# Cross-attention and feed-forward on one core: the weighted values in two visits of two head groups

## The chip, the cores and the metric

One core of a Trainium2 chip runs the whole program. Five engines work beside each other and meet only through semaphores: TensorE (PE in the profile, with its weight loads as PEld), VectorE (DVE), ScalarE (ACT), GpSimd (POOL) and SyncE (SP), which issues most transfers. The metric is the device time of one execution in microseconds (us).

## What is computed

```python
x = x + xattn(layernorm(x), ctx, ...)      # 16 heads of 32, 128 keys, softmax
x = x + ffn(layernorm(x), ...)             # sqrt((x @ cos(a))**2 + (x @ sin(b))**2)
```

x is 4 x 2048 x 512 in float32, the context 4 x 128 x 384. For each head the attention is softmax(q k^T / sqrt(32)) v, and then a 512 x 512 output projection with a bias. a and b are 512 x 512 angles, each a sum of two inputs.

## The kernel before

The 8192 rows of x are cut into 32 tiles of T = 256 rows (two halves of 128), and the tiles go round the four batches in turn, so that tile c belongs to batch c % 4. A step of the program handles four tiles at once, each in another stage. In step s, tile s is in attention and output projection, tile s+1 (`q_tile`) in its query projection and in the maxima of its scores, tile s+2 (`t1`) is loaded, normalised and transposed, tile s-1 (`ffn`) is in the feed-forward part, and tile s-2 (`done`) has its square root taken, is added up and stored. Four steps are written out ahead of a loop of seven turns with four steps each, and four behind it. In each step every engine has a fixed order of work, written out by hand, with a semaphore wait ahead of each piece that needs one. Nothing is reordered at run time, so an engine that waits holds all that stands behind it.

The attention of a tile has 16 heads, which are 8 pairs k and 4 head groups g (NG = 4, of HG = 4 heads). `pair_scores(k)` on TensorE (L904 to L914) makes the scores of two heads in PSUM bank k % 2 of `scores`. `exps(k)` on ScalarE (L524 to L527) takes their exponentials into `probs`, which has room for 4 pairs. `values(g)` on TensorE (L916 to L926) multiplies the probabilities of one head group by the values (part 0) and by a column of ones (part 1, the sums of the softmax). It is 16 matmul instructions that use 32 columns of the array each (`tile_position`), into bank g % 2 of `values_sums`. ScalarE makes the inverse of the sums through exp(-ln) in `log_sums(g)` (L532) and `inverse_sums(g)` (L537). VectorE then does one Newton round and the product in three instructions (L768, L772, L776), and splits the result in a high part (L755) and a low part (L759) for the output projection, which runs as three float32r products per weight tile (`product3`, L871). Of one head group the split comes between the instructions of the next one. `att_ready` counts the low parts, and `output_projection(0)` waits for four of them.

On TensorE a step runs so: scores of pairs 2 and 3 (those of pairs 0 and 1 were made at the end of the step before), values(0), pairs 4 and 5, values(1), query projection `q_group(0)`, pairs 6 and 7, values(2), values(3), `q_group` 1 to 3, then the output projection with the scores for the maxima (L975), the feed-forward products, and the transposes of the next inputs (L995). `q_group(0)` writes to PSUM bank 0 of `gen`. That bank was used for the first half of the transposes for the feed-forward input, so it waits until VectorE has taken the low part from there (L746, `xt2_ready`).

PSUM is full: `gen` has four banks, `scores` two and `values_sums` two. The banks 2 and 3 of `gen` serve the output projection, half of the feed-forward products, the transposed maxima and one half of the transposes.

GpSimd adds the square roots to the finished rows (L450 to L454, 2 instructions of 128 x 512) as soon as ScalarE has made them (L594, between two loads of its function table). SyncE waits for that addition, stores the rows (L356), and only then issues the twelve transfers that spread the next tile's queries over partitions (L365, `qstack`), and later the two for the negated maxima (L385). ScalarE's queue waits until the rows are stored, and issues the load of x for tile s+2 into the same buffer (L569). VectorE takes that tile's statistics (L717).

Of the kernel before, what the change touches and what calls it, by code (L numbers as in the profile page):

```python
# [17 lines left out]
ALU = mybir.AluOpType  # L18
# [5 lines left out]
P = 128  # L24
# [114 lines left out]
def xattn_ffn(nc, x, ctx_768, w_q, b_q, w_k, b_k, w_v, b_v, w_o, b_o, theta, phi, theta_noise, phi_noise, out):  # L139
    with ExitStack() as stack:  # L140
        def sb(name, shape, dt=F32):
            return stack.enter_context(nc.sbuf_tensor(name, shape, dt))
# [28 lines left out]
        xt2 = sb("xt2", [P, 2, FT, T], F32R)  # L171
        qt = sb("qt", [P, 2, NG, T], F32R)
        qstack = sb("qstack", [P, HG, NG, T], F32R)
        probs = sb("probs", [P, 4, 2, T])
        rden = sb("rden", [P, 2, T])
        att = sb("att", [P, 2, T])
        att_t = sb("att_t", [P, 2, FT, T], F32R)
# [9 lines left out]

        wk_in = v_sb[:].rearrange("p b d -> p (b d)")[:, 0:CT * D].rearrange("p (c d) -> p c d", c=CT)
        wv_in = (xres[:, 2, 0], xres[:, 2, 1], sq_imag)
        ctx_in = probs[:].rearrange("p a b n -> p (a b n)")[:, 0:NB * DC].rearrange("p (b c) -> p b c", b=NB)  # L190
        ctx_t = (xn[:, 1, 0], xn[:, 1, 1], rden[:].rearrange("p a t -> p (a t)"))
        bv_row = att[:].rearrange("p a t -> p (a t)")
        w_in = probs[:].rearrange("p a b n -> p (a b n)").rearrange("p (f d) -> p f d", f=FT)

        angle_in = [(squares[:, 0:2], xres[:, 3], xres[:, 1], xn[:, 1])[i] for i in ANGLE_BUFFER]

# [93 lines left out]
        def smax_bank(i):  # L290

            j = i % HG
            bank = (scores, values_sums)[j // 2][:, j % 2]
            return bank.rearrange("p a t -> p (a t)")

        block = stack.enter_context(nc.Block())

# [96 lines left out]
        def _(pool):  # L394
# [43 lines left out]
            def step(s):  # L438
                new, done = s + 2, s + -2

                def inverse_deviation(tile, part, stats_ready, vareps_ready, rstd_ready, xn_ready):

                    r = slice(SUB * part, SUB * (part + 1))
                    wait(pool, xn_ready, tile, 1, 0)
                    wait(pool, stats_ready, tile, 1, 1)
                    pool.tensor_tensor(vareps[:, r], meanvar[:, r, 1], eps[:, r], ALU.add).then_inc(vareps_ready, 1)  # L446
                    wait(pool, vareps_ready, tile, 1, 1)
                    pool.tensor_tensor(rstd[:, r], vareps[:, r], minus_half[:, r], ALU.pow).then_inc(rstd_ready, 1)  # L448

                if done.exists and not is_step(done, NT - 1):  # L450
                    wait(pool, root_ready, done, SUB, SUB)
                    for w in range(SUB):
                        pool.tensor_tensor(xres[:, done.batch, w], xres[:, done.batch, w], sq_real[:, w],  # L453
                                           ALU.add).then_inc(result_ready, 1)  # L454
                if is_step(s, FIRST):
                    add_noise(0)
                if new.exists:
                    inverse_deviation(new, 0, stats1_ready, vareps1_ready, rstd1_ready, xn1_ready)
                if is_step(s, FIRST + 1):
                    add_noise(5)  # L460
                if s.exists:
                    inverse_deviation(s, 1, stats2_ready, vareps2_ready, rstd2_ready, xn2_ready)
                if new.exists:

                    if is_step(s, FIRST):
                        add_noise(1)
                        pool.wait_ge(rows_loaded, 32)
                    wait(pool, xn1_ready, new, 1, 1)
                    for w in range(SUB):
                        last = pool.tensor_tensor(xres[:, new.batch, w], xres[:, new.batch, w], bo_row[:], ALU.add)  # L470
                    last.then_inc(xb_ready, 1)
                if is_step(s, FIRST):
                    add_noise(2)
                    add_noise(3)
                    add_noise(4)
                    reduce_angle(4, v_sb[:, NB - 1])
                if is_step(s, FIRST + 1):
                    pool.wait_ge(v_mm, NB)
                    for c in (6, 7):
                        add_noise(c)  # L480
                        reduce_angle(c, sq_imag)
# [4 lines left out]
        def _(act):  # L486
# [34 lines left out]
            def step(s):  # L521
                q_tile, t1, ffn, done = s + 1, s + 2, s + -1, s + -2

                def exps(tile, k):  # L524
                    wait(act, st_mm, tile, PAIRS, k + 1)
                    wait(act, pv_mm, tile, NG, k // 2 - 1)
                    act.activation(probs[:, k % 4], scores[:, k % 2], ACT.Exp, scale=SCALE).then_inc(exp_done, 1)  # L527

                def log_sums(g):
                    wait(act, pv_mm, s, NG, g + 1)  # L530
                    wait(act, att_done, s, NG, g - 1)
                    act.activation(rden[:, g % 2], values_sums[:, g % 2, 1], ACT.Ln).then_inc(logden_done, 1)  # L532

                def inverse_sums(g):

# [43 lines left out]
                if s.exists:  # L579
                    for k in range(2 if starts_early(s) else 0, 4):  # L580
                        exps(s, k)
                    for g in range(NG):
                        log_sums(g)
                        inverse_sums(g)
                        if g == 1:
                            last_x2_part()
                        if g + 2 < NG:
                            exps(s, 2 * g + 4)
                            exps(s, 2 * g + 5)
                else:  # L590
                    last_x2_part()
                if done.exists and not is_step(done, NT - 1):
# [63 lines left out]
        def _(dve):  # L656
# [34 lines left out]
            def step(s):  # L691
# [51 lines left out]
                def transposed_lo(tile, xt, banks, hi_done, ready, parts=(0, 1)):  # L743
                    for k in parts:
# [2 lines left out]
                                          xt[:, 0, 2 * k:2 * k + 2].rearrange("p f t -> p (f t)").bitcast(F32),  # L747
                                          ALU.subtract).then_inc(ready, 1)

                if s.exists:  # L750
                    wait(dve, wo_mm, s, SUB, 0)

                    def att_hi_part(g):
                        wait(dve, att_done, s, NG, g + 1)
                        dve.tensor_copy(att_t[:, 0, g], att[:, g % 2]).then_inc(att_hi, 1)  # L755

                    def att_lo_part(g):
                        wait(dve, att_hi, s, NG, g + 1)
                        dve.tensor_tensor(att_t[:, 1, g], att[:, g % 2], att_t[:, 0, g].bitcast(F32),  # L759
                                          ALU.subtract).then_inc(att_ready, 1)  # L760

                    for g in range(NG):


                        r, a = rden[:, g % 2], att[:, g % 2]
                        wait(dve, rden_ready, s, NG, g + 1)
                        wait(dve, att_ready, s, NG, g - 1)
                        dve.tensor_tensor(a, values_sums[:, g % 2, 1], r, ALU.mult).then_inc(newton_a, 1)  # L768
                        if g > 0:
                            att_hi_part(g - 1)  # L770
                        wait(dve, newton_a, s, NG, g + 1)
                        dve.scalar_tensor_tensor(r, a, 2.0, r, ALU.subtract, ALU.mult).then_inc(newton_b, 1)  # L772
                        if g > 0:
                            att_lo_part(g - 1)
                        wait(dve, newton_b, s, NG, g + 1)
                        dve.scalar_tensor_tensor(a, values_sums[:, g % 2, 0], -1.0, r, ALU.mult, ALU.mult).then_inc(att_done, 1)  # L776
                        if g == 1 and ffn.exists:
                            transposed_lo(ffn, xt2, TR2_BANK, xt2_hi, xt2_ready, (1,))
                    att_hi_part(NG - 1)
                    att_lo_part(NG - 1)  # L780
                elif ffn.exists:
                    transposed_lo(ffn, xt2, TR2_BANK, xt2_hi, xt2_ready, (1,))
                if is_step(s, FIRST + 1):
                    dve.wait_ge(rows_loaded, 32)
                    values_in(0)
# [80 lines left out]
        def _(pe):  # L866
# [34 lines left out]
            def step(s):  # L901
# [13 lines left out]

                def values(g):  # L916
                    wait(pe, exp_done, s, PAIRS, 2 * g + 2)
                    wait(pe, att_done, s, NG, g - 1)
                    for part in range(2):
                        for j in range(HG):  # L920
                            h = HG * g + j
                            last = pe.matmul(values_sums[HD * j:HD * (j + 1), g % 2, part],  # L922
                                             ones[:] if part else v_sb[:, s.batch, HD * h:HD * (h + 1)],
                                             probs[:, (2 * g + j // 2) % 4, j % 2], start=True, stop=True,
                                             tile_position=(0, HD * j))
                    last.then_inc(pv_mm, 1)  # L926

# [21 lines left out]
                if s.exists:  # L949
                    if not starts_early(s):  # L950
                        pair_scores(s, 0)
                        pair_scores(s, 1)
                    for g in range(NG):
                        if g == 2:
                            q_group(0)
                        if g + 1 < NG:
                            pair_scores(s, 2 * g + 2)
                            pair_scores(s, 2 * g + 3)
                        values(g)
                else:  # L960
                    if is_step(s, FIRST + 1):
                        v_product(0)
# [134 lines left out]
```

## Time and profile before

| what | us |
|---|---|
| median of 3 runs (lowest to highest) | 1174.19 (1172.42 to 1178.97) |
| the profiled execution | 1170.16 |
| its span, first to last instruction | 1168.2 |
| VectorE busy | 827.3 (71%) |
| ScalarE busy | 567.7 (49%) |
| GpSimd busy | 283.9 (24%) |
| TensorE's weight loads | 839.9 (72%) |
| mean granted clock of TensorE, share of full speed | 0.982 |

Busy time is the time in which an engine had an instruction under way. A row of the timeline gives the start and the length of a run of equal instructions, and in square brackets how long the engine sat idle before it and what ended that. Matmuls overlap, so the distance between the starts of two pieces says better what one of them takes than its own length does.

### The profile page before, as it was taken

To read this page: it belongs to the slowest core of one execution; us is meant where nothing else is said; L and a number is where in the kernel's file an instruction comes from. 1 tells how busy PE (TensorE), PEld (TensorE's weight loads), DVE (VectorE), ACT (ScalarE), POOL (GpSimd) and SP (SyncE) were. 2 spreads that over 40 slices of the span, in tenths; PEclk is the share of its full clock that TensorE was granted. 3 is DMA by queue.
4 is the path that set the end of the run, shared out by engine and by line. 5 is a ranking of instruction groups with operands and counts; after the bars stand their busy time and mean duration, and the time that the engine had idled before them with its cause. 6 is when DMAs were issued, how large, how long until landed. Compare 5 with 4: busy or idle time off the path is not lost.

```text
span 1168.2 us, 22990 instructions
## 1 busy us (share of the span) xinstructions
PE 1089.5 (93%) x8060; PEld 839.9 (72%) x8060; DVE 827.3 (71%) x1714; ACT 567.7 (49%) x1050; POOL 283.9 (24%) x306
## 2 busy tenths in 40 slices
PE   4777999998999899999999989999999999999997
PEld 2455777776777777776777767777777767777775
DVE  6986777776777777666777767777676767777653
ACT  3254444555554345554444555444455534555542
POOL 6482122212212211221221122122122212212211
PEclk9877999999999999999999999999999999999999
DMA  6941233331133333112333312333331133332110
GB/s 225 234 110 26 67 91 92 92 91 51 52 82 91 92 91 91 59 54 72 91 91 91 91 40 54 91 91 92 91 85 54 51 86 91 91 91 81 54 50 36
DMA packets 35544, 98.11 MB, mean 84 GB/s; under 512 B 9344, under 2 KB 10368, under 8 KB 35072
## 3 DMA queue, kind: packets, MB, share of 16 engines
q1 hardware_dynamic: 30992, 80.51, 25.0%
q10 hardware_dynamic: 4464, 16.25, 5.0%
q8 instruction: 76, 1.25, 0.5%
q14 instruction: 12, 0.10, 0.0%
HBM read 25.96 MB, written 16.78 MB: 37 GB/s over the span
## 4 chain that ended last, share of the span: by engine, by line
PE 75%; DVE 15%; issue 3%; ACT 3%; POOL 2%; DMA 1%; SPq 0%; POOLq 0%; ACTq 0%
PE gen L871 52%; PE values_sums L922 9%; PE scores L912 6%; DVE att_t L759 5%; PE gen L995 5%; PE scores L975 3%; DVE att L768 2%; DVE att_t L755 2%; DVE rden L772 2%; DVE att L776 1%; ACT rden L537 1%; ACT rden L532 1%; DMA qstack<-negmax 1%; DMA xres<-in_L_ffn_phi_noise_dram 1%; PE gen L1044 1%
## 5 line engine op out<-in xcount | busy, mean ns | idle before, releaser
L545 ACT ACTIVATE squares<-gen 128x512 f32<-128x512 f32 x128 | 76.6, 599 | 419.2 <-PE gen L871 416.4
L871 PE MATMUL gen<-wo,att_t 128*128 128x512 f32 x768 | 195.6, 403 | 17.3 <-DVE att_t L759 17.3
L871 PEld LDWEIGHTS gen<-xt,wq 128*128 128x128 f32 x1536 | 186.1, 189 | 26.9 <-issue 26.9
L871 PE MATMUL gen<-xt,wq 128*128 128x256 f32 x1536 | 199.3, 285 | 0.0
L871 PE MATMUL gen<-wsin,xt 128*128 128x512 f32 x768 | 196.2, 399 | 0.0
L871 PE MATMUL gen<-wcos,xt 128*128 128x512 f32 x768 | 193.1, 400 | 2.5 <-DVE xt L746 1.7
L453 POOL TENSOR_TENSOR xres<-xres,squares 128x512 f32<-128x512 f32 x62 | 83.9, 1374 | 414.6 <-ACT squares L594 414.6
L871 PEld LDWEIGHTS gen<-wo,att_t 128*128 128x128 f32 x768 | 139.4, 188 | 54.9 <-DVE att_t L759 15.6
L871 PEld LDWEIGHTS gen<-wcos,xt 128*128 128x128 f32 x768 | 141.6, 188 | 37.7 <-DVE xt L746 2.0
L871 PEld LDWEIGHTS gen<-wsin,xt 128*128 128x128 f32 x768 | 139.9, 188 | 30.3
L527 ACT ACTIVATE probs<-scores 128x512 f32<-128x512 f32 x256 | 138.9, 599 | 39.7 <-PE scores L912 39.4
L446 POOL TENSOR_TENSOR vareps<-meanvar,eps 128x2 f32<-128x2 f32 x64 | 21.7, 339 | 425.3 <-DVE meanvar L711 425.3
L768 DVE TENSOR_TENSOR att<-values_sums,rden 128x256 f32<-128x256 f32 x128 | 54.1, 422 | 99.9 <-ACT rden L537 98.5
L746 DVE TENSOR_TENSOR xt<-gen,xt 128x512 fp32r<-128x512 f32 x128 | 85.0, 685 | 50.1 <-ACT xt L556 50.0
L730 DVE TENSOR_REDUCE rowmax<-scores 128x4 f32<-128x512 f32 x128 | 81.9, 682 | 48.4 <-PE values_sums L975 48.4
L912 PE MATMUL scores<-qstack,kstack 97*128 97x256 f32 (+1 forms) x512 | 93.0, 305 | 22.6 <-issue 16.2
L912 PEld LDWEIGHTS scores<-qstack,kstack 97*128 97x128 f32 (+1 forms) x512 | 71.6, 195 | 39.2 <-issue 25.7
L699 DVE TENSOR_SCALAR xn<-xres,meanvar,rstd 128x512 f32<-128x512 f32 x128 | 71.9, 603 | 33.2 <-POOL rstd L448 33.2
L759 DVE TENSOR_TENSOR att_t<-att,att_t 128x256 fp32r<-128x256 f32 x128 | 87.6, 684 | 1.1
L922 PE MATMUL values_sums<-probs,v_sb 128*32 128x256 f32 x1024 | 83.1, 397 | 1.7 <-DVE att L776 1.2
L470 POOL TENSOR_TENSOR xres<-xres,bo_row 128x512 f32<-128x512 f32 x64 | 82.0, 1302 | 0.1
L730 DVE TENSOR_REDUCE rowmax<-values_sums 128x4 f32<-128x512 f32 x128 | 81.9, 681 | 0.0
(108 smaller groups left out, 1377.8 us busy)
## 6 DMA issues: line engine op xcount, KB each, us to landing
qstack<-qt SPq DMA_DIRECT2D x384, 128.0 KB, 4.1
xres<-in_x_dram ACTq DMA_DIRECT2D x31, 512.0 KB, 4.6
out_dram<-xres SPq DMA_DIRECT2D x31, 512.0 KB, 2.8
kstack<-att_t SPq DMA_DIRECT2D x8, 256.0 KB, 8.6
probs<-in_L_xattn_w_q_dram SPq DMA_DIRECT2D x1, 1024.0 KB, 5.8
probs<-in_L_xattn_w_o_dram SPq DMA_DIRECT2D x1, 1024.0 KB, 5.3
kstack<-xt SPq DMA_DIRECT2D x4, 256.0 KB, 11.5
probs<-in_ctx_dram SPq DMA_DIRECT2D x1, 768.0 KB, 4.7
```

Source lines behind the costliest of these rows:

```text
L453: pool.tensor_tensor(xres[:, done.batch, w], xres[:, done.batch, w], sq_real[:, w], ALU.add).then_inc(result_ready, 1)
L470: last = pool.tensor_tensor(xres[:, new.batch, w], xres[:, new.batch, w], bo_row[:], ALU.add)
L527: act.activation(probs[:, k % 4], scores[:, k % 2], ACT.Exp, scale=SCALE).then_inc(exp_done, 1)
L545: act.activation(sq_imag if u % 2 else sq_real[:, u // 2], gen[:, FFN_BANK[u], :], ACT.Square).then_inc(sq_done, 1)
L699: last = dve.tensor_scalar(xn[:, part, w], xres[:, tile.batch, w], meanvar[:, r, 0:1], rstd[:, r:r + 1], ALU.subtract, ALU.mult)
L730: dve.tensor_reduce(rowmax[:, w, NG * j:NG * (j + 1)], smax_bank(i).rearrange("p (g k) -> p g k", g=NG), AX.X, ALU.max).then_inc(max_ready, 1)
L746: dve.tensor_tensor(xt[:, 1, 2 * k:2 * k + 2].rearrange("p f t -> p (f t)"), gen[:, banks[k], :], xt[:, 0, 2 * k:2 * k + 2].rearrange("p f ...
L759: dve.tensor_tensor(att_t[:, 1, g], att[:, g % 2], att_t[:, 0, g].bitcast(F32), ALU.subtract).then_inc(att_ready, 1)
L768: dve.tensor_tensor(a, values_sums[:, g % 2, 1], r, ALU.mult).then_inc(newton_a, 1)
L871: last = pe.matmul(out_, left(a, f), right(b, f), start=(f == 0 and n == 0), stop=(f == FT - 1 and n == 2))
L912: last = pe.matmul(scores[:, k % 2, i], kstack[rows, j0 + i, g, tile.batch], qstack[rows, j0 + i, g], start=True, stop=True)
L922: last = pe.matmul(values_sums[HD * j:HD * (j + 1), g % 2, part], ones[:] if part else v_sb[:, s.batch, HD * h:HD * (h + 1)], probs[:, (2 ...
```

## The change

`probs` gets room for all eight pairs. TensorE's order becomes: pairs 2 and 3, `q_group(0)`, pairs 4 and 5, values(0), values(1), pairs 6 and 7, values(2), values(3), `q_group` 1 to 3. The values of the head groups 2 and 3 go to the banks 2 and 3 of `gen` and no longer back to `values_sums`. So they don't wait for VectorE to be done with groups 0 and 1, but for ScalarE's squares and for the low part of the second half of the transposes.

ScalarE's order becomes: exps of pairs 2 and 3, the high part of the second half of the transposes, pairs 4 and 5, logarithm and inverse of group 0, pairs 6 and 7, then logarithm and inverse of groups 1, 2 and 3. VectorE takes the low part of the second half of the transposes ahead of the four head groups, not behind group 1. GpSimd's addition of the finished rows waits in addition for `att_ready` of the tile in attention, that is until VectorE has written the last low part.

```diff
-        probs = sb("probs", [P, 4, 2, T])
+        probs = sb("probs", [P, PAIRS, 2, T])
...
+        def values_bank(g, part):
+            return values_sums[:, g, part] if g < 2 else gen[:, g, T * part:T * (part + 1)]
...
                 if done.exists and not is_step(done, NT - 1):
                     wait(pool, root_ready, done, SUB, SUB)
+                    wait(pool, att_ready, s, NG, NG)
...
                 def exps(tile, k):
                     wait(act, st_mm, tile, PAIRS, k + 1)
-                    wait(act, pv_mm, tile, NG, k // 2 - 1)
-                    act.activation(probs[:, k % 4], scores[:, k % 2], ACT.Exp, scale=SCALE).then_inc(exp_done, 1)
+                    wait(act, pv_mm, tile, NG, k // 2 - 3)
+                    act.activation(probs[:, k], scores[:, k % 2], ACT.Exp, scale=SCALE).then_inc(exp_done, 1)
...
-                    for g in range(NG):
+                    last_x2_part()
+                    exps(s, 4)
+                    exps(s, 5)
+                    log_sums(0)
+                    inverse_sums(0)
+                    exps(s, 6)
+                    exps(s, 7)
+                    for g in range(1, NG):
                         log_sums(g)
                         inverse_sums(g)
-                        if g == 1:
-                            last_x2_part()
-                        if g + 2 < NG:
-                            exps(s, 2 * g + 4)
-                            exps(s, 2 * g + 5)
...
+                if ffn.exists:
+                    transposed_lo(ffn, xt2, TR2_BANK, xt2_hi, xt2_ready, (1,))
                 if s.exists:
                     wait(dve, wo_mm, s, SUB, 0)
...
-                        if g == 1 and ffn.exists:
-                            transposed_lo(ffn, xt2, TR2_BANK, xt2_hi, xt2_ready, (1,))
...
                 def values(g):
                     wait(pe, exp_done, s, PAIRS, 2 * g + 2)
-                    wait(pe, att_done, s, NG, g - 1)
+                    if g < 2:
+                        wait(pe, att_done, s, NG, g - 1)
+                    elif g == 2:
+                        wait(pe, sq_done, s + -2, 2 * SUB, 2 * SUB)
+                    else:
+                        wait(pe, xt2_ready, ffn, 2, 2)
...
-                    for g in range(NG):
-                        if g == 2:
-                            q_group(0)
-                        if g + 1 < NG:
-                            pair_scores(s, 2 * g + 2)
-                            pair_scores(s, 2 * g + 3)
-                        values(g)
+                    pair_scores(s, 2)
+                    pair_scores(s, 3)
+                    q_group(0)
+                    pair_scores(s, 4)
+                    pair_scores(s, 5)
+                    values(0)
+                    values(1)
+                    pair_scores(s, 6)
+                    pair_scores(s, 7)
+                    values(2)
+                    values(3)
```

## Rows read from the trace of the kernel before

**Rows 1.** The page: busy time, and the chain that ended last by engine.
```profile
PE 1089.5 (93%) x8060; PEld 839.9 (72%) x8060; DVE 827.3 (71%) x1714; ACT 567.7 (49%) x1050; POOL 283.9 (24%) x306
PE 75%; DVE 15%; issue 3%; ACT 3%; POOL 2%; DMA 1%; SPq 0%; POOLq 0%; ACTq 0%
```

**Rows 2.** Busy time by window: length, engines' busy us, PE clock, DMA share, GB/s.
```profile
591.71:625.10 33.39, 32.86 (x250) 25.69 (x250) 24.56 (x52) 17.17 (x33) 7.30 (x9) 1.00 0.29 80
```

**Rows 3.** Waits of the whole trace: us in total, times, longest.
```profile
PE gen L871 <- DVE att_t L759: 17.3, 30, 1.3
```

**Rows 4.** Timeline of the step from 591.71, TensorE: start, length, instructions.
```profile
613.25 0.16 PEld L922 LDWEIGHTS values_sums<-probs,v_sb 128*32 128x32 f32 x8
...
614.25 0.53 PEld L912 LDWEIGHTS scores<-qstack,kstack 97*128 97x128 f32 x4 [0.41 <-ACT probs L527]
...
614.92 0.16 PEld L922 LDWEIGHTS values_sums<-probs,v_sb 128*32 128x32 f32 x8
...
615.92 1.47 PEld L871 LDWEIGHTS gen<-xt,wq 128*128 128x128 f32 x12 [0.41 <-issue]
...
617.32 0.55 PEld L912 LDWEIGHTS scores<-qstack,kstack 97*128 97x128 f32 x4
...
618.00 0.16 PEld L922 LDWEIGHTS values_sums<-probs,v_sb 128*32 128x32 f32 x8
...
619.08 0.16 PEld L922 LDWEIGHTS values_sums<-probs,v_sb 128*32 128x32 f32 x8 [0.50 <-DVE att L776]
...
620.09 4.54 PE L871 MATMUL gen<-xt,wq 128*128 128x256 f32 x36
...
625.14 3.06 PE L871 MATMUL gen<-wo,att_t 128*128 128x512 f32 x12 [0.51 <-DVE att_t L759]
```

**Rows 5.** The same step, ScalarE, VectorE and GpSimd.
```profile
613.25 0.68 DVE L746 TENSOR_TENSOR xt<-gen,xt 128x512 fp32r<-128x512 f32 x1
...
616.08 0.39 ACT L532 ACTIVATE rden<-values_sums 128x256 f32<-128x256 f32 x1
...
616.95 0.42 DVE L768 TENSOR_TENSOR att<-values_sums,rden 128x256 f32<-128x256 f32 x1 [0.36 <-ACT rden L537]
...
617.88 1.09 ACT L527 ACTIVATE probs<-scores 128x512 f32<-128x512 f32 x2 [0.47 <-PE scores L912]
...
620.00 0.42 DVE L768 TENSOR_TENSOR att<-values_sums,rden 128x256 f32<-128x256 f32 x1 [0.83 <-ACT rden L537]
...
621.55 0.41 DVE L768 TENSOR_TENSOR att<-values_sums,rden 128x256 f32<-128x256 f32 x1
...
623.52 2.71 POOL L453 TENSOR_TENSOR xres<-xres,squares 128x512 f32<-128x512 f32 x2 [12.81 <-ACT squares L594]
623.53 1.55 DVE L759 TENSOR_TENSOR att_t<-att,att_t 128x256 fp32r<-128x256 f32 x1
```

**Rows 6.** Timeline of the last tile's attention.
```profile
1129.74 0.64 PE L922 MATMUL values_sums<-probs,v_sb 128*32 128x256 f32 x8 [0.85 <-DVE att L776]
...
1133.74 0.43 DVE L759 TENSOR_TENSOR att_t<-att,att_t 128x256 fp32r<-128x256 f32 x1
```

**Rows 7.** Timeline behind 625.14: queues of SyncE and ScalarE, and VectorE.
```profile
627.09 7.57 SPq L365 DMA_DIRECT2D qstack<-qt  x12
...
629.47 0.34 ACTq L569 DMA_DIRECT2D xres<-in_x_dram  x1
...
636.27 1.27 DVE L717 BATCH_NORM_STATS2 stats<-xres 128x6 f32<-128x512 f32 x2
```

**Rows 8.** The page's DMA issues, and the waits of SyncE's queue.
```profile
xres<-in_x_dram ACTq DMA_DIRECT2D x31, 512.0 KB, 4.6
...
SPq L385 <- ACT negmax L626: 107.5, 31, 3.8
```

**Rows 9.** First tile's attention: head groups 2 and 3 on VectorE.
```profile
75.55 0.42 DVE L768 TENSOR_TENSOR att<-values_sums,rden 128x256 f32<-128x256 f32 x1 [0.79 <-ACT rden L537]
...
77.34 0.41 DVE L768 TENSOR_TENSOR att<-values_sums,rden 128x256 f32<-128x256 f32 x1
```

More of the change, by code:

```diff
@@ L189, in xattn_ffn @@
         wv_in = (xres[:, 2, 0], xres[:, 2, 1], sq_imag)
-        ctx_in = probs[:].rearrange("p a b n -> p (a b n)")[:, 0:NB * DC].rearrange("p (b c) -> p b c", b=NB)
+        ctx_in = probs[:, 0:4].rearrange("p a b n -> p (a b n)")[:, 0:NB * DC].rearrange("p (b c) -> p b c", b=NB)
         ctx_t = (xn[:, 1, 0], xn[:, 1, 1], rden[:].rearrange("p a t -> p (a t)"))
         bv_row = att[:].rearrange("p a t -> p (a t)")
-        w_in = probs[:].rearrange("p a b n -> p (a b n)").rearrange("p (f d) -> p f d", f=FT)
+        w_in = probs[:, 0:4].rearrange("p a b n -> p (a b n)").rearrange("p (f d) -> p f d", f=FT)
         angle_in = [(squares[:, 0:2], xres[:, 3], xres[:, 1], xn[:, 1])[i] for i in ANGLE_BUFFER]
@@ L531, in log_sums @@
                     wait(act, att_done, s, NG, g - 1)
-                    act.activation(rden[:, g % 2], values_sums[:, g % 2, 1], ACT.Ln).then_inc(logden_done, 1)
+                    act.activation(rden[:, g % 2], values_bank(g, 1), ACT.Ln).then_inc(logden_done, 1)
                 def inverse_sums(g):
@@ L767, in step @@
                         wait(dve, att_ready, s, NG, g - 1)
-                        dve.tensor_tensor(a, values_sums[:, g % 2, 1], r, ALU.mult).then_inc(newton_a, 1)
+                        dve.tensor_tensor(a, values_bank(g, 1), r, ALU.mult).then_inc(newton_a, 1)
                         if g > 0:
@@ L775, in step @@
                         wait(dve, newton_b, s, NG, g + 1)
-                        dve.scalar_tensor_tensor(a, values_sums[:, g % 2, 0], -1.0, r, ALU.mult, ALU.mult).then_inc(att_done, 1)
-                        if g == 1 and ffn.exists:
-                            transposed_lo(ffn, xt2, TR2_BANK, xt2_hi, xt2_ready, (1,))
+                        dve.scalar_tensor_tensor(a, values_bank(g, 0), -1.0, r, ALU.mult, ALU.mult).then_inc(att_done, 1)
                     att_hi_part(NG - 1)
                     att_lo_part(NG - 1)
-                elif ffn.exists:
-                    transposed_lo(ffn, xt2, TR2_BANK, xt2_hi, xt2_ready, (1,))
                 if is_step(s, FIRST + 1):
@@ L921, in values @@
                             h = HG * g + j
-                            last = pe.matmul(values_sums[HD * j:HD * (j + 1), g % 2, part],
+                            last = pe.matmul(values_bank(g, part)[HD * j:HD * (j + 1)],
                                              ones[:] if part else v_sb[:, s.batch, HD * h:HD * (h + 1)],
-                                             probs[:, (2 * g + j // 2) % 4, j % 2], start=True, stop=True,
+                                             probs[:, 2 * g + j // 2, j % 2], start=True, stop=True,
                                              tile_position=(0, HD * j))
```

## The prediction, made before the changed kernel was run

> **What bounds the kernel now.** I read the busy times and the chain first. TensorE is busy in 93% of the span, and three quarters of the chain that ended last are its own [rows 1]. Then I cut out one step of the loop by windows. From the start of one output projection to the next it takes 33.39 us, TensorE is busy in 32.86 of them, and its granted clock is 1.00, the upper level of 2.4 GHz [rows 2]. So 0.5 us of a step are free on TensorE. The table of waits says where: it waits 17.3 us in 30 times for the low part of the attention result, L759 [rows 3], which is 0.51 us ahead of `output_projection(0)` in the step that I follow [rows 4]. The last query products end at 620.09 + 4.54 = 624.63, the projection starts at 625.14, 0.06 us after L759 ends at 625.08 [rows 4, 5]. Elsewhere in the step TensorE goes from piece to piece. The step's length is therefore TensorE's stream, plus whatever the chain of exps, sums, logarithm and Newton rounds is late at its end. All my times below are in this step. What stands behind 625.14 is the same after the change, so the step grows by as much as 625.14 moves, unless something behind it gets late (below).
>
> **GpSimd's delayed addition.** The last L759 takes 1.55 us (623.53 to 625.08), while GpSimd's addition starts beside it at 623.52 [rows 5]. The last tile has the same instruction without the addition beside it: 0.43 us [rows 6]. So the two exclude each other, and the wait takes 1.12 us off that instruction.
> The Trainium skill, SBUF — State Buffer, section on SBUF's two separate sides, says that VectorE with two SBUF inputs and GpSimd share a port pair under an exclusive lock for the whole instruction; the trace agrees with 1.55 against 0.43 us. By that rule the delayed addition meets no victim at its new place, since VectorE's next instructions there read PSUM.
> This takes away what makes TensorE wait today, but no more than 0.51 us of it can be gained, as TensorE is ready at 624.63 only.
>
> **TensorE's new order.** I add up distances between the starts of weight loads. Pairs 2 and 3 stay where they are, and today values(0) follows at 613.25. In its place comes `q_group(0)`, which needs VectorE's low part L746 of the first half of the transposes. That runs from 613.25 to 613.93 [rows 5]. Today 2.67 us of other work (values(0), pairs 4 and 5, values(1), 613.25 to 615.92) hide it; that cover is gone. With the 0.06 us from above `q_group(0)` starts at 613.99, a new stall of 0.74 us. L746 can't come earlier, as its chain starts from the transposes that stand in front of the scores. Then: a query group up to the next load 1.40 (615.92 to 617.32), pairs 0.68 (617.32 to 618.00), values to values 1.08 (618.00 to 619.08), values to something else 1.00 (613.25 to 614.25) [rows 4]. So:
> - pairs 4 and 5 at 613.99 + 1.40 = 615.39
> - values(0) at 616.07, values(1) at 617.15
> - pairs 6 and 7 at 618.15
> - values(2) at 618.83, values(3) at 619.91
> - query groups 1 to 3 at 620.91 or 620.92, their end 4.54 later, at 625.45.
>
> The waits on the banks of `gen` cost nothing: the squares of the earlier tile were taken a step part ago, and the low part of the second half now is VectorE's first work, near 615. Exps 6 and 7 must be ready for values(3). In today's trace they start 0.56 us after their pairs' first load (617.32 to 617.88) and take 1.09 [rows 4, 5], so they run 618.71 to 619.80, just in time. TensorE thus ends its queries 0.82 us later than now (625.45 against 624.63). Even if VectorE were never late, the step would grow by 0.31 us.
> As for the visits themselves: three stretches of values become two. The rows show no price of a visit, as values followed by another kind take 1.00 us and values followed by values 1.08 [rows 4].
> The Trainium skill, TensorEngine Tiling (Array Packing), Key Properties, says that a change of tiling mode drains the engine, which speaks for fewer visits; the starts of the loads don't show it as a loss here. [...]
>
> **The late chain.** Head group 0 is finished early. Group 1 now has its logarithm behind exps 6 and 7, and this is what I expect to decide. A following ScalarE instruction starts about 0.09 us before the earlier one's end, so the logarithm starts at 619.71. From logarithm to the first Newton instruction it takes 616.95 - 616.08 = 0.87 us [rows 5]: L768 of group 1 starts at 620.58. Today group 1 is long done then, and group 2 starts at 620.00. One group occupies VectorE for 1.55 us (620.00 to 621.55), and groups 2 and 3 follow at that pace, as their logarithms are ready in time: group 3's must wait for group 1's product near 622.2 and for values(3) near 621.0, and its inverse is there before 623.68. From L768 of the last group to its L759 it is 623.53 - 621.55 = 1.98 us. So L759 starts at 620.58 + 2 x 1.55 + 1.98 = 625.66, takes 0.43, and the output projection starts at 625.66 + 0.43 + 0.06 = 626.15. Today it is 625.14. In short: + 0.58 for the later start, + 1.55 for one more round behind it, - 1.12 for the addition that is out of the way, which is **+ 1.01 us a step**. TensorE has two stalls, 0.74 ahead of `q_group(0)` and 0.70 ahead of the projection, for one of 0.51.
>
> **What moves behind it.** ScalarE's root with its two table loads now stands behind group 3's inverse, some 2 us later, and the first high parts of the queries come about 1 us later against the projection. The scores for the maxima start 3 us behind its start, so that is hidden; without that cover it would cost up to this 1 us. GpSimd's addition (2.71 us) starts at 626.1 instead of 623.52, which is 1.6 us later against the projection. SyncE stands behind it: the store, then twelve query transfers, today from 627.09 for 7.57 us, then the transfers of the maxima. There SyncE has a reserve: it waits 107.5 us in 31 times, 3.5 us each, for ScalarE's negated maxima [rows 7, 8]. Shifted by 1.6 it is still in time. The load of x follows the store on ScalarE's queue: 629.47 + 1.6 + 4.6 us to landing = 635.7 against VectorE's statistics at 636.27 [rows 7, 8], 0.6 us to spare. I take zero for all of it. The far end is the case that 1.6 us are not absorbed at all in a step, the near end nothing; no row shows a gain in it. The larger `probs` costs nothing in time.
>
> **The sum.** Tiles 2 to 30, 29 of them, have the addition beside them: 29 x 1.01 = 29.3 us. Tile 1 has no addition, and there only the distance counts that VectorE ends behind the queries, some 0.7 us. In the first tile VectorE's rounds are slower, 77.34 - 75.55 = 1.8 us [rows 9], and one more round stands at the end: + 1.8. In the last tile TensorE waited 0.85 us ahead of values(3) for VectorE [rows 6], a wait that the free banks remove: - 0.6. Together + 31.2 us. The profiled execution took 1170.16 us (its span is 1168.2), so it would take 1201.4; the median of the three runs is 4.0 us above it, at 1174.19, and by that it would be 1205.4. I predict 1204 us.
>
> **Rivals.**
> - *The forecast*, two stalls and 1 us a step: 1194 to 1214 us. Chance 0.72.
> - *The early stall is hidden.* If `q_group(0)` finds its bank free, all of the above comes 0.74 us earlier and the step grows by 0.27 us, TensorE then being ready at 624.71 and VectorE at 625.41: 29 x 0.27 + 2 = + 10 us, 1180 to 1190 us. For it: ScalarE and VectorE might order themselves a little better. Against it: L746 ends at 613.93 in a step where nothing ahead of it changed. Chance 0.12.
> - *Faster: TensorE's stream decides.* The mechanism is the drain between stretches of values. With each visit costing what the load is idle behind it, 0.41 us [rows 4], one visit less would take 0.41 off the stream, the final wait of 0.51 goes with GpSimd's wait, and the sum is up to - 0.92 a step, 27 us in all: 1147 us. It wins only when the late chain ends before 624.2, that is if the logarithm of group 1 did not stand behind exps 6 and 7, and if the stall ahead of `q_group(0)` is not there. Against it: 0.41 is there behind values followed by anything, 0.50 even between two values. Chance 0.05.
> - *A queue gets late.* If x lands over 0.6 us later than above, or the queries' transfers push the maxima's, the statistics or the first scores wait and the step grows by up to another 1 us: 1214 to 1235 us. For it: the addition now holds the store. Against it: the 3.5 us of reserve. Chance 0.09.
> - *The wait doesn't free VectorE.* If L759 keeps its 1.55 us, 29 x 1.12 = 32 us come on top: 1237 us. Against it speaks the 0.43 of the last tile. Chance 0.02.
>
> **Numbers.** Measurement tells about 0.5% of this kernel, 5.9 us, from no change. Faster by more than that: the third rival, 0.05. Within: the low end of the second one when the late chain is also shorter, 0.04. Slower: 0.91. The range of 1187 to 1218 us takes in the forecast, the upper part of the second rival and the lower part of the fourth; it leaves out less than 2 in 10.
>
> **What will show it.** In the changed trace of a step: TensorE idle ahead of the query products, released by L746, for 0.7 us in some 30 times; TensorE idle ahead of the output projection, released by L759, for 0.7 us; L759 at 0.43 us in the last group too; GpSimd's addition starting right behind the last L759; and 34.4 us from one output projection to the next. The forecast is wrong if there is no wait ahead of `q_group(0)`, if the projection waits for nothing, if group 1's first Newton instruction doesn't stand some 0.9 us behind the end of exps 7, or if statistics or first scores wait for a transfer.

## The result and the profile after

The changed kernel takes 1201.73 us (median of 4 runs, 1199.25 to 1204.21), the kernel before 1174.49 us beside it. The ratio is 1.0227 with a 95% interval of 1.019 to 1.0263. The prediction said 1204 us, in a range of 1187 to 1218. The profiled execution has a span of 1200.4 us against 1168.2, so 32.2 us are to be found in the trace; 31.2 were forecast. The sum came out well, its parts less so.

The page's busy times, and the chain that ended last, as in [rows 1]:

```profile
PE 1095.3 (91%) x8060; PEld 853.4 (71%) x8060; DVE 796.5 (66%) x1714; ACT 566.8 (47%) x1050; POOL 278.6 (23%) x306
PE 68%; DVE 17%; issue 6%; ACT 5%; POOL 2%; DMA 2%; ACTq 0%; SPq 0%; DVEq 0%; POOLq 0%
```

VectorE works 31 us less, since it is no longer held up by GpSimd, and has a larger share of the chain all the same (17% against 15%): less work, later in the step. One step by windows, as in [rows 2], and the waits, as in [rows 3]:

```profile
576.96:611.22 34.26, 32.72 (x250) 25.80 (x250) 23.45 (x52) 17.07 (x33) 7.18 (x8) 1.00 0.28 78
...
PE gen L874 <- DVE att_t L768: 27.5, 31, 5.2
PE gen L874 <- DVE xt L753: 19.7, 24, 1.7
PE scores L915 <- issue: 16.0, 6, 2.9
ACT rden L537 <- DVE att L783: 34.5, 32, 1.8
```

The step has grown from 33.39 to 34.26 us at an unchanged clock of 1.00. TensorE now waits in two places: 27.5 us in 31 times ahead of the output projection and 19.7 us in 24 times ahead of the first query products, the two stalls of the forecast (which had some 30 times for the query products). The row with 6 times belongs to the returns of the loop (below).

The timeline of the step from 576.96 us shows them in place. It starts at the scores of pairs 2 and 3, whose load is at 597.76. In the kernel before, in the step of [rows 4], it is this row:

```profile
612.57 0.54 PEld L912 LDWEIGHTS scores<-qstack,kstack 97*128 97x128 f32 x4
```

And after:

```profile
597.76 0.54 PEld L915 LDWEIGHTS scores<-qstack,kstack 97*128 97x128 f32 x4
...
598.51 0.69 DVE L753 TENSOR_TENSOR xt<-gen,xt 128x512 fp32r<-128x512 f32 x1
599.32 1.50 PEld L874 LDWEIGHTS gen<-xt,wq 128*128 128x128 f32 x12 [1.02 <-issue]
599.35 1.68 PE L874 MATMUL gen<-xt,wq 128*128 128x256 f32 x12 [0.84 <-DVE xt L753]
...
600.74 0.56 PEld L915 LDWEIGHTS scores<-qstack,kstack 97*128 97x128 f32 x4
...
601.43 0.16 PEld L930 LDWEIGHTS values_sums<-probs,v_sb 128*32 128x32 f32 x8
...
602.10 0.35 PEld L930 LDWEIGHTS values_sums<-probs,v_sb 128*32 128x32 f32 x8
...
603.29 0.53 PEld L915 LDWEIGHTS scores<-qstack,kstack 97*128 97x128 f32 x4 [0.41 <-issue]
...
603.84 1.08 ACT L532 ACTIVATE probs<-scores 128x512 f32<-128x512 f32 x2 [0.44 <-PE scores L915]
...
603.96 0.16 PEld L930 LDWEIGHTS gen<-probs,v_sb 128*32 128x32 f32 x8
...
604.81 0.39 ACT L537 ACTIVATE rden<-values_sums 128x256 f32<-128x256 f32 x1
...
604.97 0.16 PEld L930 LDWEIGHTS gen<-probs,v_sb 128*32 128x32 f32 x8 [0.42 <-ACT probs L532]
...
605.68 0.42 DVE L775 TENSOR_TENSOR att<-values_sums,rden 128x256 f32<-128x256 f32 x1 [0.90 <-ACT rden L542]
...
605.98 4.54 PE L874 MATMUL gen<-xt,wq 128*128 128x256 f32 x36
...
610.74 0.43 DVE L768 TENSOR_TENSOR att_t<-att,att_t 128x256 fp32r<-128x256 f32 x1
611.22 3.06 PE L874 MATMUL gen<-wo,att_t 128*128 128x512 f32 x12 [0.70 <-DVE att_t L768]
611.25 2.54 POOL L458 TENSOR_TENSOR xres<-xres,squares 128x512 f32<-128x512 f32 x2 [15.33 <-DVE att_t L768]
```

Against [rows 4, 5]: the last low part takes 0.43 instead of 1.55 us, and GpSimd's addition starts 0.08 us behind its end. But the logarithm of group 1 (604.81) stands behind exps 6 and 7 (603.84 to 604.92), so VectorE starts group 1 at 605.68, when TensorE is about to begin its last three query groups. In the kernel before it was then starting group 2. From the load of pairs 2 and 3 to the output projection it takes 13.46 us (597.76 to 611.22); before it was 12.57 (612.57 to 625.14). The step shown is the first one behind a return of the loop. In the later ones of each turn TensorE is idle for 0.76 us ahead of the first query products instead of 0.84, and the step takes 34.17 to 34.21 us.

Here is where the 32.2 us are, from the starts of `output_projection(0)` of all 32 tiles (81.67, 148.43, 1103.63 and 1136.44 us before and 86.23, 157.13, 1136.30 and 1168.65 after, for tiles 0, 2, 30 and 31):

| stretch | before | after | more | forecast |
|---|---|---|---|---|
| to tile 0 | 81.67 | 86.23 | 4.56 | 1.8 |
| tile 0 to 2 | 66.76 | 70.90 | 4.14 | 1.7 |
| tile 2 to 30 (28 steps) | 955.20 | 979.17 | 23.97 | 28.3 |
| tile 30 to the end | 64.57 | 64.10 | -0.47 | -0.6 |

### The profile page after: what moved, and what is told of

Read it like the earlier page. It is cut to its first block, busy times and chain, and to the rows that moved or that the text cites. A ratio compares the mean times of both kernels' runs of the same rounds, so it can differ in the third digit from the quotient of the medians.

```text
span 1200.4 us, 23000 instructions
## 1 busy us (share of the span) xinstructions
PE 1095.3 (91%) x8060; PEld 853.4 (71%) x8060; DVE 796.5 (66%) x1714; ACT 566.8 (47%) x1050; POOL 278.6 (23%) x306
## 4 chain that ended last, share of the span: by engine, by line
PE 68%; DVE 17%; issue 6%; ACT 5%; POOL 2%; DMA 2%; ACTq 0%; SPq 0%; DVEq 0%; POOLq 0%
PE gen L874 51%; PE values_sums L930 5%; PE scores L915 5%; DVE att L775 3%; PE gen L1007 3%; PE scores L987 3%; DVE att_t L768 3%; DVE rden L779 3%; DVE att_t L764 2%; ACT probs L532 2%; DVE att L783 2%; DVE squares L743 1%; DVE xt L753 1%; ACT squares L550 1%; ACT rden L542 1%
## 5 line engine op out<-in xcount | busy, mean ns | idle before, releaser
L874 PE MATMUL gen<-wo,att_t 128*128 128x512 f32 x768 | 198.3, 407 | 27.5 <-DVE att_t L768 27.5
L874 PE MATMUL gen<-xt,wq 128*128 128x256 f32 x1536 | 205.2, 291 | 17.9 <-DVE xt L753 17.9
L874 PEld LDWEIGHTS gen<-xt,wq 128*128 128x128 f32 x1536 | 193.4, 196 | 35.8 <-issue 34.9
L458 POOL TENSOR_TENSOR xres<-xres,squares 128x512 f32<-128x512 f32 x62 | 78.7, 1290 | 489.7 <-DVE att_t L768 483.7
L775 DVE TENSOR_TENSOR att<-values_sums,rden 128x256 f32<-128x256 f32 x64 | 27.2, 425 | 117.5 <-ACT rden L542 117.5
L794 DVE SCALAR_TENSOR_TENSOR qt<-gen,bq_col,qt 128x256 fp32r<-128x256 f32 x128 | 53.1, 477 | 47.2 <-ACT qt L612 47.2
L561 ACT ACTIVATE xt<-gen 128x512 fp32r<-128x512 f32 x128 | 73.3, 600 | 11.5 <-PE gen L1007 11.5
```

The costliest lines, as they stand in the source:

```text
L561: act.activation(xt[:, 0, 2 * k:2 * k + 2].rearrange("p f t -> p (f t)"), gen[:, banks[k], :], ACT.Copy).then_inc(ready, 1)
L775: dve.tensor_tensor(a, values_bank(g, 1), r, ALU.mult).then_inc(newton_a, 1)
L874: last = pe.matmul(out_, left(a, f), right(b, f), start=(f == 0 and n == 0), stop=(f == FT - 1 and n == 2))
```

## Experiments

Each ratio is against the kernel before, run beside it on the same chip: the first four on one chip, where it took 1175.35 us, the others on another, where it took 1171.57. The first four start from the changed kernel and the fifth from the kernel before; the last two lie between the two kernels. Ordinary step means the distance between two output projections inside a turn of the loop: 33.39 us in the kernel before, 34.20 (34.17 to 34.29) in the changed one.

**The wait of GpSimd, taken away.**

```diff
                     wait(pool, root_ready, done, SUB, SUB)
-                    wait(pool, att_ready, s, NG, NG)
```

> The changed kernel, but GpSimd's addition of the finished rows doesn't wait for the last low part. Theory (the two instructions exclude each other): the addition is released by ScalarE's root, which in the changed order ends just ahead of the last L768 (610.61 against 610.74 us in the step at 600 us). So L768 takes about 1.55 us again instead of 0.43, the output projection starts 1.1 us later, a step takes 35.3 us, and the kernel some 1232 us. Rival (ScalarE's root is now so late that the wait is needless): L768 stays at 0.43, the store goes out earlier, and the time stays at 1202 us.

1247.47 us, ratio 1.063 (1.0596 to 1.0664). The timeline of a step, and the projection of the step behind it:

```profile
594.40 2.69 POOL L457 TENSOR_TENSOR xres<-xres,squares 128x512 f32<-128x512 f32 x2 [18.30 <-ACT squares L600]
594.46 1.49 DVE L767 TENSOR_TENSOR att_t<-att,att_t 128x256 fp32r<-128x256 f32 x1
...
631.34 4.61 PE L873 MATMUL gen<-wo,att_t 128*128 128x512 f32 x12 [1.77 <-DVE att_t L767]
```

The low part takes 1.49 us, as the theory has it, and ordinary steps without more are 35.25 to 35.36 us long. Eleven others, the last of them right behind the loop, have 36.76 to 36.82: in the one from 631.34 to 668.14 us the first projection takes 4.61 us instead of 3.06, behind an idle time of 1.77 us. By windows, as in [rows 2], the mean granted clock in these 4.61 us is 0.63, and it is 1.00 in the projection at 596.00, behind an idle time of 1.78 us:

```profile
631.34:635.95 4.61, 4.61 (x16) 3.39 (x16) 1.66 (x4) 1.21 (x4) 1.09 (x1) 0.63 0.53 173
596.00:599.06 3.06, 3.06 (x16) 2.24 (x16) 1.66 (x4) 1.21 (x4) 1.09 (x1) 1.00 0.30 120
```

That second cost of some 1.5 us was in neither theory. Eleven times 1.5 are 16.5 us, about the 15 us between 1232 and 1247.

**The early stall, filled.**

```diff
                     pair_scores(s, 3)
+                    values(0)
                     q_group(0)
                     pair_scores(s, 4)
                     pair_scores(s, 5)
-                    values(0)
                     values(1)
```

> The changed kernel, but TensorE does values(0) between pairs 2 and 3 and q_group(0), so that the stall ahead of q_group(0) has work in it; the values then come in three visits. Theory (the early stall of 0.8 us is passed on in full, as the late chain hangs on TensorE's pairs 6 and 7): the stall goes, everything behind comes about 0.77 us earlier less some 0.2 us for the visit, a step takes 33.6 us, and the kernel about 1185 us. Rival (only the late chain counts, and it is set by ScalarE's and VectorE's own order): the stall goes, but the wait ahead of the output projection grows by as much, and the time stays at 1202 us.

1185.02 us, ratio 1.0096 (1.0062 to 1.0131), ordinary step 33.53 to 33.56 us. The wait ahead of the query products is gone from the loop, the one ahead of the projection is still there:

```profile
605.47 3.07 PE L874 MATMUL gen<-wo,att_t 128*128 128x512 f32 x12 [0.75 <-DVE att_t L768]
```

The step is 0.66 us shorter, where the expectation had 0.8 less some 0.2 us for the visit. So the early stall is passed on to the late chain, as expected, and the rival falls.

**Group 1's logarithm ahead of exps 6 and 7.**

```diff
                     exps(s, 5)
-                    log_sums(0)
-                    inverse_sums(0)
+                    for g in range(2):
+                        log_sums(g)
+                        inverse_sums(g)
                     exps(s, 6)
                     exps(s, 7)
-                    for g in range(1, NG):
+                    for g in range(2, NG):
```

> The changed kernel, but ScalarE makes logarithm and inverse of group 1 ahead of exps 6 and 7. Theory (group 1's place behind exps 6 and 7 makes the late chain late, by one round of VectorE): VectorE is done with the last low part near 610.1 instead of 611.2 us, so that it no longer decides, while exps 6 and 7 come 0.35 us later and delay values(3) and the queries. TensorE's queries then end near 610.85, no wait is left ahead of the output projection, a step takes some 33.85 us and the kernel about 1192 us. Rival (the stretch from exps 7 over values(3) is what decides): the time rises by the 0.35 us of each step, to about 1212 us.

1173.65 us, ratio 1.0006 (0.9981 to 1.003): with this one move the changed kernel is as fast as the kernel before. The order of ScalarE was the main cause. TensorE's timeline, in a step that has a turn of the loop in it:

```profile
419.81 0.64 PE L931 MATMUL gen<-probs,v_sb 128*32 128x256 f32 x8 [0.41 <-ACT probs L532]
...
420.81 4.49 PE L875 MATMUL gen<-xt,wq 128*128 128x256 f32 x36
425.14 2.98 PE L875 MATMUL gen<-wo,att_t 128*128 128x512 f32 x12
```

The wait for the exps is there (0.41 us ahead of values(3)), none ahead of the projection. But the ordinary step is 33.54 and not 33.85 us, and the total is 18 us below the expectation. Two terms were off. First, the projection starts 4.33 us behind the start of the last query products when nothing holds it, 0.16 before their recorded end in these rows and 0.21 before the end that [rows 4] record, as its first weights are loaded beneath them; the expectation, like the prediction, let it start at the end. Second, the turns of the loop cost less here (below). Of the 28 us that this move gives back, the ordinary steps hold 28 times 0.66, some 18 us; the rest lies in the turns of the loop and the first two tiles, where the clock differs between the two profiles.

**Both.**

> The changed kernel with both: values(0) ahead of q_group(0), and group 1's logarithm and inverse ahead of exps 6 and 7. Theory (two stalls, each the changed order's own, and they add): no wait ahead of q_group(0), none ahead of the output projection, a step of 33.3 us, and about 1175 us. Rival (the gains overlap, the same time being taken away twice): not under 1184 us, the time of the better one alone.

1178.76 us, ratio 1.003 (0.9999 to 1.006). The ordinary step is 33.27 us, the theory's value, and the rival's time (not under 1184) falls. But the gains don't add in full: alone each gives 0.66 us a step, together 0.93 (34.20 to 33.27). TensorE now comes earlier to values(3), and exps 7 hold it there, as ScalarE makes group 1's logarithm and inverse first:

```profile
596.83 0.64 PE L931 MATMUL gen<-probs,v_sb 128*32 128x256 f32 x8
...
598.59 0.64 PE L931 MATMUL gen<-probs,v_sb 128*32 128x256 f32 x8 [0.69 <-ACT probs L532]
```

values(3) starts 1.76 us behind values(2); in the kernel with the logarithm alone it was 1.48 (418.33 to 419.81).

And the kernel is no faster than with the logarithm alone, because of the turns of the loop. At each of its six returns to the first step TensorE has 2.3 to 2.9 us without work. In this kernel's profile the clock falls to the lower level of 1.2 GHz for a while behind all six of them, in the other's behind two. Windows of 2 us over such a turn (columns as in [rows 2]), first of this kernel, then of the one with the logarithm alone at a turn where the clock stays:

```profile
418.00:420.00 2.00, 2.00 (x18) 0.79 (x18) 0.50 (x1) 1.47 (x3) 0.00 (x0) 0.52 0.00 0
420.00:422.00 2.00, 2.00 (x12) 2.00 (x13) 0.19 (x1) 0.00 (x0) 0.00 (x0) 0.63 0.00 0
```

```profile
414.00:416.00 2.00, 2.00 (x20) 1.81 (x23) 0.53 (x1) 1.69 (x4) 0.00 (x0) 1.00 0.00 0
416.00:418.00 2.00, 2.00 (x34) 1.12 (x27) 0.27 (x2) 1.75 (x5) 0.00 (x0) 1.00 0.00 0
```

The steps with a turn in them are longer than ordinary ones by 31 us in sum here, 14 us with the logarithm alone (clock down behind two of six), 20 in the kernel before (one of six) and 21 in the changed one (five of six). These sums are of one execution each, and the one profiled here is the longest of ten (1183.02 us, the median being 1178.76). What decides whether the clock falls there stays open. The Trainium skill, Runtime: NRT & Kernel Launch, Instruction fetch mechanics, says that a taken branch can stop an engine until its instructions are fetched; no run here tests whether that is the gap.

**GpSimd's wait alone, in the kernel before.**

```diff
                     wait(pool, root_ready, done, SUB, SUB)
+                    wait(pool, att_ready, s, NG, NG)
```

> The kernel before, with nothing but GpSimd's wait for the last low part added. Theory (in the kernel before, the addition beside the last L759 is the whole wait of TensorE ahead of the output projection): L759 takes 0.43 us, VectorE is done at 624.0 in the step at 600 us, ahead of TensorE's queries (624.63), and the 0.51 us of each step go: 29 x 0.51 = 15 us, 1160 us. Rival (the later store delays the load of x or the queries' transfers): less than 15 us gained, or more time than before, with waits of the statistics or of the first scores for a transfer.

1148.41 us against 1171.57, ratio 0.9815 (0.9772 to 0.9859). Its timeline, as in [rows 4, 5]:

```profile
606.85 4.49 PE L872 MATMUL gen<-xt,wq 128*128 128x256 f32 x36
...
610.29 0.43 DVE L760 TENSOR_TENSOR att_t<-att,att_t 128x256 fp32r<-128x256 f32 x1
610.79 2.54 POOL L454 TENSOR_TENSOR xres<-xres,squares 128x512 f32<-128x512 f32 x2 [13.36 <-DVE att_t L760]
611.18 2.98 PE L872 MATMUL gen<-wo,att_t 128*128 128x512 f32 x12
```

The projection starts 4.33 us behind the query products instead of 5.05 (620.09 to 625.14 in [rows 4]). So the stall that the row gave as 0.51 us was worth 0.72, and the step is 32.61 us, 0.78 less, where the expectation had 0.51. No wait for a transfer is new. This one line holds nearly all that the change gains, and alone it beats both kernels.

**Free banks in the old order, without and with that wait.** Both are the changed kernel with TensorE's old loop over the head groups and, on ScalarE, each group's logarithm and inverse followed by two exps again; the second half of the transposes stays first.

```diff
...
+                    for g in range(NG):
+                        if g == 2:
+                            q_group(0)
+                        if g + 1 < NG:
+                            pair_scores(s, 2 * g + 2)
+                            pair_scores(s, 2 * g + 3)
+                        values(g)
...
```

> The kernel before in its own order on TensorE, with the values of groups 2 and 3 in the banks 2 and 3 of gen, eight pairs of probabilities, and the second half of the transposes taken ahead of the head groups, without GpSimd's wait. Theory (values(3) waited for VectorE, 0.4 us, and free banks remove that, but L759 beside GpSimd's addition still ends at the same time): values(3) follows values(2) after some 0.67 us of loads instead of 1.08, TensorE waits about 0.9 us ahead of the output projection, and the time stays within 3 us of 1174. Rival (the removed wait on VectorE moves the late chain too): 1162 us.

1175.51 us, ratio 1.0034 (1.001 to 1.0057), step 33.32: the time stays, as the theory had it, or is slightly worse. Its two rows were missed: the projection waits 0.55 us instead of 0.9, and values(3) starts some 1.0 us behind values(2) and not 0.67.

> The same as b2_banks, with GpSimd's wait. Theory (the two go together: with L759 at 0.43 us, TensorE's own stream decides, and it is 0.4 us shorter by the free banks): no wait ahead of the output projection, a step of about 32.5 us, 29 x 0.9 = 26 us less than before, 1148 us. Rival (two values in a row are worth nothing, as the prediction took it): the same time as with GpSimd's wait alone, 1160 us.

1147.42 us, ratio 0.9802 (0.9767 to 0.9837), step 32.54. The expected time was met, but not by the expected cause:

```profile
609.94 0.16 PEld L927 LDWEIGHTS gen<-probs,v_sb 128*32 128x32 f32 x8
...
610.96 0.16 PEld L927 LDWEIGHTS gen<-probs,v_sb 128*32 128x32 f32 x8 [0.43 <-ACT probs L532]
```

values(3) no longer waits for VectorE, but for exps 7, and starts 1.02 us behind values(2) instead of 1.08. The banks are worth 0.07 us of a step, and the rest of the gain is GpSimd's wait. This kernel is level with GpSimd's wait alone: their intervals lie over each other.

Put beside each other, the ordinary steps take the change apart. The kernel before has 33.39 us, GpSimd's wait makes it 32.61 and the free banks 32.54. With TensorE's new order on top it is 33.27 when both stalls are taken out, as in the run with both moves, and 34.20 with them, which is the changed kernel.

## Why the prediction came out as it did

**Right, and shown by a run.** GpSimd's addition and the last low part exclude each other: the low part takes 1.55 us in the kernel before, 0.43 after, 1.49 when only the wait is taken away, 0.43 when only the wait is added. The Trainium skill, SBUF — State Buffer, section on SBUF's two separate sides, has this as an exclusive lock; all four rows agree with it. The stall ahead of `q_group(0)`, whose cover went away, is there in the loop's ordinary steps (0.84 us in the step shown and 0.76 in most, for 0.74 forecast), though not in those with a turn, and filling it gave 0.66 us a step back. The late chain through group 1 decided: L775 of group 1 starts 7.92 us behind the load of pairs 2 and 3 (8.01 by the prediction), and the last low part comes 5.06 us later (5.08). Taking group 1's logarithm out from behind the exps gave 0.66 us a step back and removed the wait. The queues of SyncE and ScalarE absorbed the later store: nothing waits for x or for the queries' transfers in the loop.

**Mis-sized: a visit of the values.** The prediction read values(2) to values(3) as 1.08 us and concluded that two values in a row cost no less than two apart. That row [rows 4] carries a wait in brackets, for VectorE. Where nothing holds the second one, as values(0) and values(1) after the change, it starts 0.67 us behind the first, and the pair takes 1.86 us (601.43 to 603.29) where two single visits took 2.00 (613.25 to 614.25, and 614.92 to 615.92). So a visit less is worth 0.14 us, against 1.08 + 1.00 = 2.08 in the prediction's sum. By 0.22 us its stream was too long. Against that the first query products began 0.14 us later than forecast in the step shown (1.56 us behind the pairs' load for 1.42), so the growth of the stretch up to the projection was 0.89 us instead of 1.01. In most other steps they begin 1.47 or 1.48 us behind it, and the growth is 0.81 us, which is 0.2 less than forecast; the visits' 0.22 less these 0.06 are most of that. 28 times 0.2 are 5.6 us; the first step of each turn and the turns themselves give back 1.3, and 4.3 us are what the 28 steps were over-estimated by.
The Trainium skill, TensorEngine Tiling (Array Packing), Key Properties, has a drain at each change of mode. The 0.14 us and the 0.41 us of idle loads behind each visit agree with it; the prediction was wrong to say that the rows show no price of a visit.

**Mis-sized: the stall in the projection's row.** The prediction counted 0.51 us as the most that could be won there, because the row's idle time was 0.51 us. The experiment measured 0.72: idle time is counted from the recorded end of the last product, but a successor that nothing holds starts 0.21 us before that end (4.33 us behind the start of products recorded with 4.54). That didn't hurt the sum of the changed kernel, in which VectorE sets the projection's start, but it made the share that GpSimd's wait can give 0.2 us a step too small, and the expectations of two experiments with it.

**Missed: the first tiles.** 8.7 us were lost there for 3.5 forecast. 1.3 us stand ahead of the first scores (66.13 us for 64.81), where the trace waits for a transfer; over the nine profiles this start lies between 63.65 and 69.04, so these 1.3 us can't be put down to the change. From there to the first projection it takes 20.10 us for 16.86, 3.2 more where 1.8 were forecast: TensorE's idle time ahead of it grew to 5.22 us, and with it came the third part, that the clock fell. The row of the first output projection after the change, a window over it, and the row with GpSimd's wait alone:

```profile
86.23 5.46 PE L874 MATMUL gen<-wo,att_t 128*128 128x512 f32 x12 [5.22 <-DVE att_t L768]
```

```profile
86.20:91.70 5.50, 5.47 (x16) 3.88 (x16) 2.90 (x8) 0.39 (x1) 5.16 (x6) 0.50 0.76 168
```

```profile
81.08 3.04 PE L872 MATMUL gen<-wo,att_t 128*128 128x512 f32 x12 [1.35 <-DVE att_t L760]
```

The same twelve products take 5.46 instead of 3.04 us, at a granted clock of 0.50, the lower level. In the nine profiles they took 4.50 to 5.46 us behind an idle time of 3.49 to 5.22, and 3.04 or 3.05 behind one of 0.84 to 1.85. The prediction priced longer waits by their length alone. The total came out close because this miss and the over-estimated steps have opposite signs.

**The rivals.** That TensorE's stream would decide and make the kernel faster fell: in the step shown the projection stood idle for 0.70 us until the late chain ended. Its price per visit was also three times too high (0.41 for 0.14 us). That the early stall is hidden fell by 24 waits of some 0.8 us. That a queue gets late fell, as nothing in the loop waits for a transfer, and so did the one in which GpSimd's wait frees nothing, by the 0.43 us.

## What to carry to other kernels

Merging work into fewer, longer stretches moves the first result of the chain behind it: here group 1's logarithm went behind two exps, and putting it ahead of them again gave 28 us back, while a visit saved 0.14 us a step. Before moving a piece of work, look for what it hid, and what it now stands behind on each other engine. And take a change apart: one line of this one, a wait that keeps GpSimd off VectorE's last instruction, was worth 23 us by itself, in an engine that is busy for a quarter of the time.

## What the runs showed of the hardware

- A GpSimd instruction of some 1.3 us (two take 2.54 us when nothing stands beside them) that starts just ahead of a VectorE instruction can hold it up for most of its own length: VectorE's 0.43 us became 1.55 us where GpSimd had started 0.01 us earlier, and 1.49 us where it had started 0.06 us earlier.
- A wait of TensorE can cost more than the idle time that its row shows. In this kernel 0.21 us of overlap at its end were lost (0.72 us for a row of 0.51). Behind 1.76 to 1.83 us of idle time the clock was at the lower level for a part of the next projection in 14 of 29 cases (4.61 for 3.06 us in the one shown) and stayed in the others. In the first tile it was there behind 3.49 to 5.22 us in all five profiles that have such a wait.
- Each return to the loop's first step leaves TensorE without work for 2.3 to 2.9 us. The sum over the six of them was between 14 and 31 us in nine profiles of kernels that differ in their order, their banks and one wait. A gain of 0.27 us in each ordinary step vanished in that.
